# First stage of an image block: one ring of four PSUM banks, the forward transform spread over four steps, the convolution in four 64x64 tiles

## The edit

The two banks for centring and the two for turned input and transform become one ring of four, used in the order in which ScalarE empties them, with one semaphore `freed`. The convolution and the turned result share the other four. A convolution step is now 7 rows of the upper and 7 of the lower half of the image: each image and each half is a tile of 64 x 64 (`tile_position`), four tiles to a tap. For the lower half the images change places in the output partitions, so that the padded signs of the lower half are centred with a matrix whose two halves are exchanged; the rows of the lower half are thus centred twice, once for the signs and once for the tokens. The transform of pair `it - 2` moves from the late chunks to all four steps, and the order on ScalarE and VectorE follows.

```diff
-CROWS = 8
+HROWS = HGT // 2
+CROWS = 7
+NSTEP = NCONV // 2
+SROWS = 8
+NSIGN = 4
+NCEN = 3 * NSIGN
+RING1 = 4
-    center = np.kron(np.eye(2), np.eye(CH) - 1.0 / CH)
+    center = np.kron(np.hstack([np.eye(2), np.eye(2)[::-1]]), np.eye(CH) - 1.0 / CH)
...
-        p_cen = own.enter_context(nc.psum_tensor("p_cen", [128, 2, 512], F32))
-        p_conv = own.enter_context(nc.psum_tensor("p_conv", [128, 2, 512], F32))
-        p_xt = own.enter_context(nc.psum_tensor("p_xt", [128, 2, 512], F32))
-        p_rt = own.enter_context(nc.psum_tensor("p_rt", [128, 2, 512], F32))
+        ring = own.enter_context(nc.psum_tensor("ring_norm", [128, RING1, 512], F32))
+        p_conv = own.enter_context(nc.psum_tensor("p_conv", [128, 4, 512], F32))
...
+        def centred(k):
+            i, kind = divmod(k, 3)
+            first = SROWS * i
+            if kind == 1:
+                return 0, first, min(SROWS, HROWS + 1 - first)
+            if kind == 0:
+                return 1, HROWS - 1 + first, min(SROWS, HROWS + 1 - first)
+            return 0, HROWS + 1 + first, min(SROWS, HROWS - 1 - first)
...
+            def bank_free(*chunk):
+                if at[chunk] >= RING1:
+                    pe.wait_ge(freed, at[chunk] - RING1 + 1)
...
-            def convolve(q, c):
-                g = NCONV * q + c
-                pe.wait_ge(sign_done, NCONV * q + min(c + 2, NCONV))
-                if g >= 2:
-                    pe.wait_ge(r_done, g - 1)
+            def convolve(q, j):
+                if j == 0:
+                    pe.wait_ge(freed, until("cen", q, NCEN - 1))
+                    if there(q - 1):
+                        pe.wait_ge(r_done, NCONV * (q - 1) + 6)
+                elif j == 1:
+                    if there(q - 1):
+                        pe.wait_ge(x1_done, NTOK * (q - 1) + NTOK)
+                else:
+                    pe.wait_ge(r_done, NCONV * q + 2 * j - 2)
+                bank = p_conv[:, 2 * (j % 2):2 * (j % 2) + 2, :]
                 for t in range(9):
-                    rows = slice(CROWS * c + t // 3, CROWS * c + t // 3 + CROWS)
-                    mm = nc.tensor.matmul(p_conv[:, g % 2, 0:CW], keep["conv_w"][:, t, :],
-                                          pad[q % 2][:, rows, t % 3:t % 3 + WID], start=(t == 0), stop=(t == 8))
-                mm.then_inc(conv_ready, 1)
+                    rows = slice(CROWS * j + t // 3, CROWS * j + t // 3 + CROWS)
+                    for h in range(2):
+                        for k in range(2):
+                            out = k if h == 0 else 1 - k
+                            mm = nc.tensor.matmul(bank[CH * out:CH * out + CH, h, 0:CW],
+                                                  keep["conv_w"][CH * k:CH * k + CH, t, CH * k:CH * k + CH],
+                                                  pad[q % 2][CH * k:CH * k + CH, h, rows, t % 3:t % 3 + WID],
+                                                  start=(t == 0), stop=(t == 8), tile_position=(CH * k, CH * out))
+                        if t == 8:
+                            mm.then_inc(conv_ready, 1)
...
             for it in TURNS:
-                for c in range(NCONV):
+                for j in range(4):
                     if there(it):
-                        convolve(it, c)
-                    if c < 4 and there(it + 1):
-                        turn_x(it + 1, 2 * c)
-                        turn_x(it + 1, 2 * c + 1)
-                    if c >= 4 and there(it - 2):
-                        for k in range(3 * (c - 4), min(3 * (c - 4) + 3, NTOK)):
-                            step1(it - 2, k)
+                        convolve(it, j)
+                    for c in (2 * j, 2 * j + 1):
+                        if there(it + 1):
+                            turn_x(it + 1, c)
+                    for c in (2 * j, 2 * j + 1):
+                        if there(it - 2):
+                            step1(it - 2, c)
+                if there(it + 2):
+                    for c in range(NCEN - NSIGN):
+                        center(it + 2, c)
                 for c in range(NTOK):
-                    if c < NCONV and there(it + 2):
-                        center(it + 2, c)
                     if there(it):
                         turn_r(it, c)
+                    if c % 2 == 0 and there(it + 2) and NCEN - NSIGN + c // 2 < NCEN:
+                        center(it + 2, NCEN - NSIGN + c // 2)
...
             for it in TURNS:        # ScalarE
-                if there(it + 1):
-                    for c in range(NTOK):
-                        copy_x(it + 1, c)
-                if there(it - 1):
-                    for h in range(2):
-                        square2(it - 1, h)
+                for j in range(4):
+                    for c in (2 * j, 2 * j + 1):
+                        if there(it + 1):
+                            copy_x(it + 1, c)
+                    for c in (2 * j, 2 * j + 1):
+                        if there(it - 2):
+                            save_z(it - 2, c)
+                    if j >= 2 and there(it - 1):
+                        square2(it - 1, j - 2)
+                for c in range(NCEN):
+                    if there(it + 2):
+                        signs(it + 2, c)
+                    if c == 7 and (there(it + 1) or there(it - 1)):
+                        square_root(it)
                 if there(it + 1):
                     add_bias(it + 1)
-                if there(it - 2):
-                    for c in range(NTOK):
-                        save_z(it - 2, c)
-                for c in range(NCONV):
-                    if there(it + 2):
-                        signs(it + 2, c)
-                    if c == 1 and (there(it + 1) or there(it - 1)):
-                        square_root(it)
```

More of the change, by code:

```diff
@@ L250, in _ @@
             sp.dma_start(keep["ident"][:], d["c_ident"]).then_inc(loaded["const"], 16)
-            sp.dma_start(keep["center"][:], d["c_center"]).then_inc(loaded["const"], 16)
+            sp.dma_start(keep["center"][:].rearrange("p s n -> p (s n)"), d["c_center"]).then_inc(loaded["const"], 16)
             sp.dma_start(mix[:, 0:4], d["log_weights"].partition_broadcast(128)).then_inc(loaded["mix"], 16)
@@ L446, in x_of, with bank_of, until @@
             return x_all[:, TOK * (q % 3):TOK * (q % 3) + TOK]
+        def centred(k):
[6 more added lines that the diff above has]
+            return 0, HROWS + 1 + first, min(SROWS, HROWS - 1 - first)
+        at, count = {}, 0
+        for it in TURNS:
+            for j in range(4):
+                for c in (2 * j, 2 * j + 1):
+                    if there(it + 1):
+                        at["x", it + 1, c], count = count, count + 1
+                for c in (2 * j, 2 * j + 1):
+                    if there(it - 2):
+                        at["z", it - 2, c], count = count, count + 1
+            for c in range(NCEN):
+                if there(it + 2):
+                    at["cen", it + 2, c], count = count, count + 1
+        def bank_of(*chunk):
+            return ring[:, at[chunk] % RING1, :]
+        def until(*chunk):
+            return at[chunk] + 1
         def roots_of(it):
@@ L463, in _ @@
                 if there(it - 2):
-                    sp.wait_ge(z_saved, NTOK * (it - 2) + NTOK)
+                    sp.wait_ge(freed, until("z", it - 2, NTOK - 1))
                     sp.dma_start(d["z"][:, :, 128 * (it - 2):128 * (it - 2) + 128],
@@ L488, in _ @@
         def _(pe):
+            def bank_free(*chunk):
+                if at[chunk] >= RING1:
+                    pe.wait_ge(freed, at[chunk] - RING1 + 1)
             def center(q, c):
-                g = NCONV * q + c
                 if c == 0:
                     pe.wait_ge(x_loaded[q % 3], 16 * (q // 3 + 1))
-                if g >= 2:
-                    pe.wait_ge(sign_done, g - 1)
-                nc.tensor.matmul(p_cen[:, g % 2, 0:CW], keep["center"][:], x_of(q)[:, CW * c:CW * c + CW],
+                bank_free("cen", q, c)
+                h, row, n = centred(c)
+                nc.tensor.matmul(bank_of("cen", q, c)[:, 0:WID * n], keep["center"][:, h, :],
+                                 x_of(q)[:, WID * row:WID * row + WID * n],
                                  start=True, stop=True).then_inc(cen_ready, 1)
@@ L501, in turn_x @@
                 if c == 0:
[L502 to L507, removed]
+                    pe.wait_ge(freed, until("cen", q, NCEN - 1))
+                bank_free("x", q, c)
                 for j in range(ACH):
@@ L533, in turn_r @@
                     a = ACH * c + j
-                    mm = nc.tensor.transpose(p_rt[0:NB, c % 2, 128 * j:128 * j + 128], x_of(q)[:, a:TOK:NA],
+                    mm = nc.tensor.transpose(p_conv[0:NB, 2 + c % 2, 128 * j:128 * j + 128], x_of(q)[:, a:TOK:NA],
                                              keep["ident"][:])
@@ L538, in step1 @@
             def step1(q, c):
[L540 to L545, removed]
+                bank_free("z", q, c)
```

(53 more changed lines are left out.)

15 lines of the change are left out of this document (7 added, 8 removed).

## The program it belongs to

```python
x = x + conv_ref(ln_c(x))            # x: (32, 64, 56, 56)
t = to_tokens(x)
t = t + ffn_ref(ln_t(t))             # spectral filters, by transforms along the tokens
x = from_tokens(t, x)

# ln_c: (v - mean over channels) / sqrt(var over channels + 1e-6); ln_t: the same with 1e-5
# conv_ref: sign(v), 3x3 convolution with binary weights, padding 1, batch norm, plus v
```

## The kernel as it stood

| | before |
|---|---|
| median of three runs | 1603.73 us (1602.16 to 1607.21) |
| profiled execution, its own time | 1594.29 us |
| its span in the profile | 1592.6 us |
| mean granted clock of TensorE | 0.918 |
| busy: PE, DVE, ACT, POOL | 82%, 62%, 52%, 32% of the span |

### Its profile

The page is one execution under the profiler, slowest core; times in us unless marked ns, Lnnn a source line. Parts: engine busy times, 40 slices in busy tenths (PEclk is TensorE's granted clock), DMA queues, the critical chain, the costliest instruction groups (busy, mean ns, idle before and its releaser), DMA issues. The chain is left out here.

```text
span 1592.6 us, 34784 instructions
## 1 busy us (share of the span) xinstructions
PE 1309.8 (82%) x13633; PEld 906.4 (57%) x13633; DVE 994.5 (62%) x1404; ACT 828.9 (52%) x1455; POOL 502.2 (32%) x441
## 2 busy tenths in 40 slices
PE   1888888888888888846989999999999991967757
PEld 1444444444444444412869899889899880433323
DVE  5287777767767776777647777667777760523324
ACT  0866666666666666225546556556556550222212
POOL 2135555555555555540022232222232232000000
PEclk9999999999999999968989999999999995978878
DMA  6022444444444442743499998889889876988883
GB/s 204 1 81 87 131 131 134 134 134 134 134 134 134 134 134 94 150 148 116 141 294 276 272 271 269 253 252 260 247 265 274 250 220 233 372 324 320 338 338 152
DMA packets 179612, 317.40 MB, mean 199 GB/s; under 512 B 14805, under 2 KB 154423, under 8 KB 162935
## 3 DMA queue, kind: packets, MB, share of 16 engines
q1 hardware_dynamic: 164966, 257.40, 52.0%
q0 software_dynamic: 14592, 59.26, 10.2%
HBM read 162.86 MB, written 153.76 MB: 199 GB/s over the span
## 5 line engine op out<-in xcount | busy, mean ns | idle before, releaser
L969 POOL DMA_DIRECT2D w_scratch<-wf x256 | 151.2, 594 | 454.0 <-ACT y_sb L1147 418.8
L522 PE MATMUL p_conv<-signs_padded,conv_w 128*128 128x448 bf16 x1008 | 232.4, 380 | 23.9 <-DVE x_all L701 23.9
L1028 PE MATMUL ring<-v_mov,m_sta 105*128 105x128 f16 x4096 | 234.1, 219 | 0.5 <-issue 0.5
L1028 PEld LDWEIGHTS ring<-v_mov,m_sta 105*128 105x128 f16 x4096 | 231.5, 98 | 1.0 <-issue 0.6
L551 PE MATMUL p_xt<-u_t,step_masked 98*128 98x512 f32 x256 | 148.8, 712 | 79.5 <-ACT z_sb L603 71.1
L456 POOL TENSOR_TENSOR u_t<-u_t,root 98x1024 f32<-98x1024 f32 x62 | 118.1, 1937 | 291.7 <-DVE root L745 291.7
L1164 DVE COPY hf<-ring 128x512 f32<-128x512 f32 x256 | 168.7, 689 | 27.5 <-PE ring L1028 26.5
L1147 ACT ACTIVATE hf<-ring 128x512 f32<-128x512 f32 x256 | 152.9, 597 | 59.5 <-PE ring L1028 57.6
L522 PEld LDWEIGHTS p_conv<-signs_padded,conv_w 128*128 128x128 bf16 x1008 | 101.8, 103 | 142.4 <-issue 74.5
L1297 PE MATMUL p_out<-w_in,last_masked 128*98 128x512 f32 x256 | 142.9, 643 | 23.8 <-DMA w_in<-w_scratch 23.8
L1353 ACT ACTIVATE out_sb<-p_turn 128x392 f32<-128x392 f32 x128 | 62.6, 498 | 191.7 <-PE p_turn L1309 177.4
(11 more groups left out here) (133 smaller groups left out, 1986.5 us busy)
## 6 DMA issues: line engine op xcount, KB each, us to landing
z_in<-z_scratch SPq DMA_DIRECT2D x32, 1076.5 KB, 8.3
z_scratch<-z_sb SPq DMA_DIRECT2D x16, 2048.0 KB, 8.9
y_scratch<-y_sb SPq DMA_DIRECT2D x32, 1024.0 KB, 9.0
yt<-y_scratch SPq DMA_DIRECT2D x64, 512.0 KB, 6.4
w_scratch<-wf POOLq DMA_DIRECT2D x256, 128.0 KB, 5.3
w_in<-w_scratch SPq DMA_DIRECT2D x8, 4096.0 KB, 14.9
x_all<-in_x SPq DMA_DIRECT2D x16, 1568.0 KB, 7.5
x_scratch<-x_t SPq DMA_DIRECT2D x16, 1568.0 KB
```

The lines of the kernel that those rows point to most:

```text
L522: mm = nc.tensor.matmul(p_conv[:, g % 2, 0:CW], keep["conv_w"][:, t, :], pad[q % 2][:, rows, t % 3:t % 3 + WID], start=(t == 0), stop=(t = ...
L969: nc.gpsimd.dma_start(w_units[u, h, s, c], wf[64 * c:64 * c + 64, 2 * h + s].rearrange("p (g n) -> p g n", n=256)).then_inc(w_stored, 16)
L1028: mm = nc.tensor.matmul(bank[:, 2 * NF * i:2 * NF * i + 2 * NF], m_sta[:, 2 * e + 1 - n:2 * e + 3 - n, :].rearrange("k b d -> k (b d)"), v ...
```

## Timing with the edit

The kernel now needs 8.0% less time.

| | before | after |
|---|---|---|
| median | 1602.95 us (4 runs, 1599.99 to 1607.21) | 1475.1 us (4 runs, 1473.6 to 1476.14) |
| ratio to before | | 0.920 (95%: 0.9176 to 0.9223) |
| profiled execution, its span | 1594.29, 1592.6 us | 1476.14, 1474.5 us |
| first stage, from the first root to the last | 643.06 us | 514.51 us |
| busy PE, DVE, ACT, POOL | 82, 62, 52, 32% | 85, 67, 56, 34% |

What follows compares the result with a forecast made beforehand. No engine was full; TensorE came first, with waits in the order. Per turn, 3.3 us less work plus most of 4.55 and 1.7 made 9.5 at best, less 2.9: 6.6, over 16 turns 106; 1603.7 - 106 = 1498 us, range 1460 to 1550.

Steps and rivals of the forecast that it cites:

- TensorE stands 4.55 us for a bank that ScalarE empties late: First stage, forward transform: ring and spread transform should remove most of this 4.55 us wait and 1.7 us at lower clock.
- The 1.7 us: First stage, convolution chunk after TensorE's idle time: it runs at 3.57 us instead of 1.89, the granted clock being down.
- Four tiles side by side: First-stage convolution: 36 groups of four tiles at 0.184 us, 6.6 us a turn instead of 13.2, so 6.6 less.
- The second centring of the lower half: First-stage centring on TensorE: 85 rows instead of 56, 9.8 us a turn instead of 6.4, 3.3 us more.
- New waits: At the head of a first-stage turn and before the result is turned: an estimated 2.9 us given back.
- A turn 6.6 us less: First stage: a turn of about 34.2 us instead of 40.87, over 16 turns 106 us, giving 1498 us.
- The other side: First-stage tiles run one after another: a turn 10.4 us longer, about 1770 us; chance of slower 0.07.

## Afterwards

### Why the prediction was right, and where its terms were off

The main cause of the 8% is that TensorE no longer stands for a bank that ScalarE empties late and keeps its full clock, which takes the new order and the ring of four banks together. With the full-array convolution and every row centred once, thus with new order and ring but without tiles, the kernel took 1522.24 us, 76 us less than before (1598.07 beside it), and a turn (one pass of the stage's loop, from one root of the variances to the next) 35.34 us instead of 40.87. The tiles, with the second centring that comes with them, gave the rest, 47 us by the medians (1475.1 us) and 52 by the ratios to before (0.953 to 0.920). The profiled executions divide it in the same way: the second stage starts 70.4 us earlier by order and ring, 48.4 more by the tiles. New order here means that of TensorE, ScalarE and VectorE, with steps of 7 and 7 rows; no run separates these, and none has the ring or the order alone with the full-array convolution.

Alone the tiles do not pay. With the tiles and the second centring in the divided banks, ScalarE's order and the late transform of before, it took 1650.91 us, 48 us slower than before. The ring added to that gave 1564.02 us (87 less), the new order 1554.27 (97 less), both 1475.1 (176 less), nearly the sum. With tiles and ring TensorE still stood 5.65 us at the late saves, and the clock granted from 250 to 410 us was 0.89. With tiles and new order it was 1.00, but TensorE waited 22 us of these 160 in short pieces, for its two banks.

- *TensorE stands 4.55 us for a bank that ScalarE empties late, then loses 1.7 us to a lower clock; ring and spread transform remove most of these 6.2 us a turn.* Right in kind. TensorE's waits fell from 5.75 to 1.5 us a turn, its granted clock over the same 160 us rose from 0.91 to 1.00, and order and ring alone shortened a turn by 5.5 us. The 1.7 us was too small: only the one convolution chunk was counted, and the transform chunks beside it ran slowly too. The whole stretch (306.97 to 315.49 us, granted clock 0.62) took 8.5 us for work that takes about 5.2 at full clock, an estimate from the 3.44 us that follow it. The date behind the wait is ScalarE's: its saves of the transform began 18.27 us after the root before the change, with the tiles alone, and with tiles and ring, because they stood behind squares of GpSimd's late half and behind the bias.
- *Four tiles side by side take 0.184 us a group, 6.6 us a turn instead of 13.2.* Side by side is right, and 4 x 1.64 = 6.6 us were measured from step to step. The Trainium skill says in "TensorEngine Tiling (Array Packing)", section "Tiling Modes", that different tiles can load weights and multiply in parallel; the trace agrees, 36 matmuls of 0.33 us each in 1.71 us. The saving was put 1.1 us too high. The 1.89 us of a chunk contain the end of its last matmul, beside which the next work already runs; from start to start it is 1.72 (289.55 to 291.27 us), seven chunks are 12.1 us, and the full array in the new order took 4 x 3.02 = 12.1 us too, so 5.5 us are saved. That 0.184 us a group was met is in part luck: 1.72 us would have given 0.167, and a group of four tiles measured 0.182 (1.64 / 9). Of the 5.5 us the turn shows 3.4 to 3.8 (35.34 and 35.68 us to 31.89).
- *The second centring of the lower half costs 3.3 us a turn.* The price that missed most when it was tested. Between the full-array runs that centre twice and once a turn differs by 0.34 us, and 3.1 us more lie ahead of the first root. With the full array TensorE, once relieved of the second centring, waits 1.7 us a turn for VectorE to empty result banks instead of 0.4. After the change TensorE centres while VectorE is at three sums (6.8 us) that it must finish before it can add result and input: the sums end at 271.14 us, the turned result starts at 270.93. That a kernel with tiles would gain as little by centring once is read from these rows; no run has tiles and one centring. TensorE does spend the 3.3 us, but in time in which it would otherwise wait, as the turn's end is set there by VectorE.
- *New waits give back 2.9 us, at the head of the turn (the transform for GpSimd's scaling, the second convolution step for the last residual sum) and before the turned result, behind eight centrings.* Too large. TensorE's waits are 1.5 us a turn in all. The one for GpSimd's scaling is there, 0.51 us; none for the last residual sum is; the eight centrings end as VectorE's sums end and cost nothing. Unforeseen were 0.5 us for ScalarE's signs, 0.4 for a result bank, and about 0.7 us by which the full-array work behind the four groups of tiles takes longer.
- *A turn 6.6 us less, over 16 turns 106 us, 1498 us.* A turn measured 9.0 us less (40.87 to 31.89). TensorE's account of it about closes: 4.25 us less waiting, 3.4 at the lower clock, 5.5 of convolution, less 3.3 for centring and 0.7 behind the tiles, together 9.1. Against the prediction's terms, waits and clock brought 6.9 us net where 6.2 - 2.9 = 3.3 were forecast, and the convolution 5.5 instead of 6.6; that is the difference of 2.4 us. But 16 x 9.0 would be 144 us, and the second stage starts only 118.8 us earlier: the turns at both ends, where a phase is missing, are shorter and gain less. A turn's gain too small and a count of full turns too large offset each other in part, so the nearness of 106 to what was measured is luck in part.
- *The other side, tiles that run one after another.* They do not: nine groups of four take 1.64 us, where nine of them in turn would be 144 x 0.184 / 4 = 6.6 us. The way to a slower kernel that was real in this design was another, tiles without new order and ring (1650.91 us). There the wait stays, the tiles' saving ahead of it turns into waiting (5.92 us for 4.55), and the second centring with its place ahead of the turned result costs time: from the first centring to the next root 14.75 us pass instead of 10.01.

### What to carry to other kernels

Before pricing faster work on the busiest engine, look for a date that another engine's order fixes: here the saves came 18.27 us after the root in the three kernels with ScalarE's old order, and what TensorE saved ahead of that date became waiting, followed by work at a lower clock. Hold a part of a change against the right base: ring and order look like 34 and 44 us against the kernel before, but they are worth 87 and 97 us, for the tiles with the second centring alone stand 48 us above that kernel. And price added work by what runs beside it: a second centring that filled 3.3 us of TensorE cost 0.34 us a turn where VectorE was at its sums, while moving four of seven centrings behind an instruction that waits for VectorE cost 24 us in total (1545.86 against 1522.24 us; 21 us between the first and the last root).

### What the runs showed of the hardware

Some of VectorE's instructions were held by GpSimd's. The small scaling of the means takes 0.20 us where GpSimd is idle (96.58 us, after the change), but 0.27 us in the steady turns after the change, 0.74 us before it, and 1.75 us in many turns of the kernel with full-array convolution, one centring of every row and three of seven centrings ahead of the turned result. In each of these it starts inside one of GpSimd's four multiplications (7.49 us together, 1.87 each) and ends 0.05 to 0.06 us after that one. In the last case:

```profile
272.51 7.49 POOL L485 TENSOR_TENSOR u_t<-u_t,root 98x1024 f32<-98x1024 f32 x4 [16.84 <-DVE root L784]
...
278.30 1.75 DVE L720 TENSOR_SCALAR mean<-mean 98x64 f32<-98x64 f32 x1
```

The multiplications end at 280.00 us, the scaling at 280.05.

The centring with two SBUF inputs on VectorE takes 3.44 us in the steady turns before the change and 2.88 after it. In both it starts inside the last of these multiplications and ends 2.14 us after it (298.07 and 295.93 us; 288.48 and 286.34). Where it starts behind them it took 3.05 to 3.09 us, beside GpSimd's own centring, so this is not the whole account. Together 1.0 us of these two instructions' time a turn went away with no change to them, only to their place beside GpSimd's. The Trainium skill, in "SBUF — State Buffer", section "SBUF: two separate sides", calls the port pair that both share an exclusive lock, held for the whole instruction, for VectorE's instructions in a two-port mode or with two SBUF inputs; the 1.75 us agree with it.
